# A layer of sliding-window attention and top-2 experts: routing by top-eight instructions, V and the last gates by other products, k spread by DMA, and a new order

**Trace summary.** The page is one execution under the profiler, slowest core; times in us unless marked ns, Lnnn a source line. Parts: engine busy times, 40 slices in busy tenths (PEclk is TensorE's granted clock), DMA queues, the critical chain, the costliest instruction groups (busy, mean ns, idle before and its releaser), DMA issues.

```text
span 390.7 us, 9879 instructions
## 1 busy us (share of the span) xinstructions
PE 324.3 (83%) x3536; PEld 250.3 (64%) x3536; DVE 277.2 (71%) x679; ACT 213.2 (55%) x443; POOL 200.3 (51%) x177
## 2 busy tenths in 40 slices
PE   3584579999899979997899989997999788986991
PEld 1453455677677756786677766775678666764681
DVE  1058429965799668984898579966898499858462
ACT  2926383566447764669356844776466933351141
POOL 5137111767168723775277716873377526760341
PEclk9688557999999999999999999999999999999898
DMA  5610010901064303801091206420360009000901
GB/s 154 256 27 3 0 55 20 226 4 56 1 158 93 81 0 73 172 26 54 3 218 23 81 0 154 91 81 0 78 140 26 1 5 216 4 27 5 215 0 54
DMA packets 21718, 28.16 MB, mean 72 GB/s; under 512 B 1920, under 2 KB 10816, under 8 KB 21696
## 3 DMA queue, kind: packets, MB, share of 16 engines
q1 hardware_dynamic: 21696, 27.86, 29.4%
HBM read 25.50 MB, written 2.36 MB: 71 GB/s over the span
## 4 chain that ended last, share of the span: by engine, by line
DVE 29%; PE 26%; ACT 23%; issue 15%; POOL 5%; DVEq 1%; DMA 1%; SPq 0%; ACTq 0%; POOLq 0%
ACT vbd L481 8%; PE pd L733 7%; ACT k_groups L451 5%; DVE pt L632 4%; DVE hid L607 4%; DVE sf L622 3%; ACT x L501 3%; PE m L826 3%; ACT th L427 2%; POOL sf L373 2%; DVE ga L600 2%; PE sc L783 2%; PE pg L690 2%; POOL p_prev L380 2%; PE m L770 2%
## 5 line engine op out<-in xcount | busy, mean ns | idle before, releaser
L387 POOL TENSOR_TENSOR hid<-hid,gate_rows 128x512 f32<-128x512 f32 x61 | 77.7, 1290 | 25.2 <-DMA gate_rows<-gates_scratch 17.5
L380 POOL TENSOR_TENSOR p_prev<-pt,alibi_prev 128x512 f32<-128x512 f32 x32 | 56.0, 1759 | 65.0 <-DVE pt L632 64.9
L783 PE MATMUL sc<-k_groups,q_heads 128*128 128x256 f32 (+1 forms) x256 | 65.9, 404 | 6.2 <-DVE sf L622 6.0
L427 ACT ACTIVATE th<-pg 128x512 f32<-128x512 f32 (+1 forms) x72 | 42.7, 593 | 44.7 <-PE pg L692 43.3
L733 PEld LDWEIGHTS pd<-wd,hid 128*128 128x128 f32 x512 | 64.2, 191 | 3.7
L733 PE MATMUL pd<-wd,hid 128*128 128x128 f32 x512 | 65.7, 275 | 0.0
L600 DVE SCALAR_TENSOR_TENSOR ga<-th,pg 128x512 f32<-128x512 f32 (+1 forms) x72 | 49.4, 685 | 18.3 <-ACT th L427 14.3
L373 POOL TENSOR_TENSOR sf<-sf,mx 128x512 f32<-128x512 f32 x32 | 33.6, 1048 | 55.6 <-DVE mx L626 55.6
L783 PEld LDWEIGHTS sc<-k_groups,q_heads 128*128 128x128 f32 x256 | 48.9, 205 | 17.0 <-issue 10.6
L607 DVE SCALAR_TENSOR_TENSOR hid<-ga,pu 128x512 f32<-128x512 f32 (+1 forms) x72 | 49.2, 683 | 15.0 <-PE pu L692 13.7
L690 PE MATMUL pg<-xh,wg_hi 128*128 128x512 f32 (+1 forms) x72 | 35.1, 487 | 13.8 <-DVE ga L600 8.4
(11 more groups left out here) (90 smaller groups left out, 553.4 us busy)
## 6 DMA issues: line engine op xcount, KB each, us to landing
gate_rows<-gates_scratch SPq DMA_DIRECT2D x32, 512.0 KB, 7.9
xtin<-in_xt SPq DMA_DIRECT2D x8, 256.0 KB, 8.1
xtv<-in_xt SPq DMA_DIRECT2D x8, 256.0 KB, 2.8
xin<-in_x SPq DMA_DIRECT2D x8, 256.0 KB, 3.1
out<-ob SPq DMA_DIRECT2D x8, 256.0 KB, 2.3
hid<-in_w_gate SPq DMA_DIRECT2D x1, 552.0 KB, 6.2
hid<-in_w_up SPq DMA_DIRECT2D x1, 544.0 KB, 6.1
wd<-in_w_down SPq DMA_DIRECT2D x1, 512.0 KB, 5.9
```

Source lines behind the costliest of these rows:

```text
L380: pool.tensor_tensor(p_prev[:, t % 2].rearrange("p g s w -> p (g s w)"), pt[:, t % 2].rearrange("p g s w -> p (g s w)"), alibi_prev[:, :], ...
L387: pool.tensor_tensor(hid[:, j, :], hid[:, j, :], gate_rows[:, j - 1, :], ALU.mult).then_inc(gated, 1)
L427: act.activation(th[0:rows, j % 2, :], pg[0:rows, :], ACT.Tanh, scale=0.5).then_inc(tanh_out, 1)
L783: last = pe.matmul(sc[:, s, :, k0:2 * W], q_heads[:, n].rearrange("p h w -> p (h w)"), k_groups[:, :, W * (n - 1) + k0:W * (n + 1)], start ...
```

**Timings so far.**

| what | us |
|---|---|
| measured time, median of 3 runs (lowest, highest) | 393.42 (393.36, 393.83) |
| the profiled execution: its time, its span | 392.49, 390.7 |
| busy in the span: TensorE, VectorE, ScalarE, GpSimd | 324.3, 277.2, 213.2, 200.3 |
| busy from 0 to 16 us: TensorE, VectorE, ScalarE, GpSimd | 7.24, 1.09, 8.60, 6.26 |
| busy from 16 to 58 us, the same | 26.11, 20.38, 23.98, 14.19 |
| busy from 348 to 391 us, the same | 28.51, 23.39, 10.79, 10.75 |
| mean granted clock of TensorE, of full speed | 0.943 |
| issue to landing of one quarter of the gates' way back (gate_rows), median | 7.9 |

**Reference program.**

```python
x = layernorm(x + attention(x, qkv_w, qkv_b, proj_w, proj_b))   # x: 8 x 512 x 128 f32, eps 1e-5, no scale or shift
out = layernorm(x + ffn(x, gate_w, gate_b, shared weights, expert weights))

def attention(x):                     # 16 heads of 8
    q, k, v = split(x @ qkv_w.T + qkv_b)
    s = q @ k.T * 8 ** -0.5 + slope[head] * (m - n)     # n: query, m: key
    s = where(n - 32 < m <= n, s, -inf)                 # causal, window of 32
    return (softmax(s) @ v) @ proj_w.T + proj_b

def ffn(x):                           # 16 experts of width 64, and one shared
    r = sigmoid(x @ gate_w + gate_b)                    # 16 values for each token
    values, experts = top_k(r, 2)                       # the lower number first where two are equal
    values /= sum(values)
    mlp = lambda x, g, u, d: (silu(x @ g) * (x @ u)) @ d
    return x + mlp(x, shared) + sum_i values[i] * mlp(x, expert[experts[i]])
```

**Modification.**

- Routing takes the two largest values and their places from VectorE's top-eight instructions (max and max_index, one for each tile of tokens) and builds the gates from them with one compare and multiply for each of the two and each tile; before, reductions and compares over all tiles did it.
- The small sums behind a norm's rstd and shift move from VectorE to GpSimd.
- The division behind the attention is done once for two tiles; the products' place in PSUM now holds two tiles.
- The product V is made of 64 small products that put each result in the rows where ScalarE's copy wants it, and four copies take the place of sixteen.
- k gets its bias in one ScalarE instruction, and four DMAs put its quarters into place; the first batch is placed as before.
- In the last turn alone the gates are spread over the partitions by eight products of TensorE with a matrix of ones and zeros: the odd ones are copied to SBUF by ScalarE for GpSimd, the even ones are read by VectorE from PSUM.
- The order of the steps is new in all three tables.

```diff
 TURN = dict(
-    PE=[("scores", 0), ("gate_w", 0), ("down", 5), ("logits_t",), ("scores", 1), ("down", 6), ("gate_w", 1),
-        ("up", 0), ("down", 7), ("gates_t",), ("gate_w", 2), ("scores", 2), ("up", 1), ("gate_w", 3), ("qk",),
-        ("pv", 0), ("up", 2), ("scores", 3), ("gate_w", 4), ("down", 8), ("up", 3), ("gate_w", 5), ("pv", 1),
-        ("down", 0), ("up", 4), ("pv", 2), ("gate_w", 6), ("down", 1), ("pv", 3), ("up", 5), ("heads_t",),
-        ("gate_w", 7), ("proj",), ("down", 2), ("down", 3), ("up", 6), ("v",), ("down", 4), ("up", 7),
-        ("gate_w", 8), ("up", 8), ("x1_t",)],
...
+    PE=[("scores", 0), ("gate_w", 0), ("logits_t",), ("down", 5), ("down", 6), ("up", 0), ("scores", 1),
+        ("down", 7), ("gate_w", 1), ("down", 8), ("up", 1), ("gates_t",), ("gate_w", 2), ("scores", 2),
+        ("down", 0), ("pv", 0), ("gate_w", 3), ("scores", 3), ("up", 2), ("gate_w", 4), ("qk",), ("down", 1),
+        ("pv", 1), ("gate_w", 5), ("up", 3), ("pv", 2), ("pv", 3), ("up", 4), ("gate_w", 6), ("heads_t",),
+        ("up", 5), ("proj",), ("up", 6), ("gate_w", 7), ("v",), ("down", 2), ("down", 3), ("up", 7), ("gate_w", 8),
+        ("down", 4), ("x1_t",), ("up", 8)],
...
 DRAIN = dict(
-    PE=[("down", 5), ("gate_w", 0), ("logits_t",), ("up", 0), ("down", 6), ("down", 7), ("gate_w", 1),
-        ("gates_t",), ("down", 8), ("up", 1), ("gate_w", 2), ("gate_w", 3), ("down", 0), ("up", 2), ("gate_w", 4),
-        ("up", 3), ("gate_w", 5), ("up", 4), ("down", 1), ("up", 5), ("down", 2), ("gate_w", 6), ("up", 6),
-        ("down", 3), ("gate_w", 7), ("up", 7), ("down", 4), ("gate_w", 8), ("up", 8)],
+    PE=[("gate_w", 0), ("up", 0), ("logits_t",), ("down", 5), ("down", 6), ("down", 7), ("down", 8), ("gate_w", 1),
+        ("gates_t",), ("gate_w", 2), ("up", 1), ("spread", 1), ("up", 2), ("gate_w", 3), ("spread", 2),
+        ("spread", 3), ("gate_w", 4), ("down", 0), ("up", 3), ("spread", 4), ("gate_w", 5), ("up", 4), ("down", 1),
+        ("gate_w", 6), ("spread", 5), ("up", 5), ("spread", 6), ("down", 2), ("gate_w", 7), ("up", 6), ("down", 3),
+        ("spread", 7), ("gate_w", 8), ("up", 7), ("spread", 8), ("down", 4), ("up", 8)],
...
-        pv = bank[:, 0:H * (HD + 1)].rearrange("p (h d) -> p h d", d=HD + 1)
+        pv = bank[:, 0:2 * H * (HD + 1)].rearrange("p (t h d) -> p t h d", t=2, d=HD + 1)
...
+        def gates_psum(j):
+            return (m0[:, :], m1[:, :])[j // 2 % 2] if j % 2 else \
+                sc[:, :, :, :].rearrange("p s g w -> p (s g w)")[:, N * (j // 2 % 2):N * (j // 2 % 2 + 1)]
...
+            def place_k(b):
+
+                sp.wait_ge(k_out, b + 1)
+                apart(sp)
+                sp.wait_ge(sc_mm, 4 * b)
+                apart(sp)
+                for g in range(G):
+                    r = slice(32 * g, 32 * (g + 1))
+                    sp.dma_start(k_groups[r, g, :], k[r, :]).then_inc(k_in, 16)
...
+            def normalise(ready, count, mv, rstd, shift, done, b):
+
+                pool.wait_ge(ready, count)
+                apart(pool)
+                pool.tensor_scalar(shift[:, :], mv[:, :, 0], -1.0, None, ALU.mult)
+                pool.tensor_scalar(rstd[:, :], mv[:, :, 1], EPS, None, ALU.add).then_inc(done, 1)
+                pool.wait_ge(done, 3 * b + 1)
+                pool.tensor_tensor(rstd[:, :], rstd[:, :], minus_half[:, :], ALU.pow).then_inc(done, 1)
+                pool.wait_ge(done, 3 * b + 2)
+                pool.tensor_tensor(shift[:, :], shift[:, :], rstd[:, :], ALU.mult).then_inc(done, 1)
...
-                        pool.wait_ge(gates_in[0 if j <= E // 4 else 1], 32 * bf + 32)
+                        if isinstance(bf, int) and bf == B - 1:
+                            pool.wait_ge(odd_out, j // 2 + 1)
+                        else:
+                            pool.wait_ge(gates_in[0 if j <= E // 4 else 1], 32 * bf + 32)
...
-                        pool.wait_ge(ln2, 4 * bo + 4)
-                        pool.tensor_tensor(rstd2[:, :], rstd2[:, :], minus_half[:, :], ALU.pow).then_inc(rstd2_done, 1)
-                        pool.wait_ge(rstd2_done, 2 * bo + 1)
-                        pool.tensor_tensor(shift2[:, :], shift2[:, :], rstd2[:, :], ALU.mult).then_inc(rstd2_done, 1)
+                        normalise(ln2, 2 * bo + 2, mv2, rstd2, shift2, rstd2_done, bo)
...
+                    if kind == "spread":
+                        j = step[1]
+                        act.wait_ge(odd_mm, j // 2 + 1)
+                        act.wait_ge(gated, (NC_ - 1) * bf)
+                        act.activation(gate_rows[:, j - 1, :], gates_psum(j), ACT.Copy).then_inc(odd_out, 1)
...
-                        if not first_pre:
-                            act.wait_ge(sc_mm, 4 * bp)
-                        for g in range(G):
-                            r = slice(32 * g, 32 * (g + 1))
-                            last = act.activation(k_groups[r, g, :], m1[r, :], ACT.Identity, bias=bqkv[r, 1:2])
-                        last.then_inc(k_out, 1)
+                        if first_pre:
+                            for g in range(G):
+                                r = slice(32 * g, 32 * (g + 1))
+                                last = act.activation(k_groups[r, g, :], m1[r, :], ACT.Identity, bias=bqkv[r, 1:2])
+                            last.then_inc(k_out, 1)
+                        else:
+                            if not (isinstance(bp, int) and bp == 1):
+                                act.wait_ge(k_in, K_IN * (bp - 1))
+                            act.activation(k[:, :], m1[:, :], ACT.Identity, bias=bqkv[:, 1:2]).then_inc(k_out, 1)
...
-                        for s in range(SBT):
-                            last = act.activation(
-                                vbd[W * h:W * (h + 1), :, :, h, 0:HD].rearrange("p (t s) g d -> p t s g d", s=SBT)[:, :, s],
-                                m1[W * s:W * (s + 1), :].rearrange("p (t g h d) -> p t g h d", t=T, h=HG, d=HD)[:, :, :, h],
-                                ACT.Copy)
-                        last.then_inc(v_out, 1)
+                        act.activation(vbd[W * h:W * (h + 1), :, :, h, 0:HD],
+                                       m1[W * h:W * (h + 1), :].rearrange("p (n g d) -> p n g d", n=SB, d=HD),
+                                       ACT.Copy).then_inc(v_out, 1)
...
-            def mean_and_variance(link, src, mv, var):
+            def mean_and_variance(link, src, stats, mv, done):
                 for t in range(T):
                     last = dve.bn_stats(stats[:, t, :], src[:, t, :])
                 link(last, alone=True)
                 for t in range(T):
                     last = dve.bn_aggr(mv[:, t, :], stats[:, t, :])
-                link(last)
-                link(dve.tensor_scalar(var[:, :], mv[:, :, 1], EPS, None, ALU.add))
-
-            def per_token(v):
-                return v.rearrange("p (t a) -> p t a", a=1).broadcast_to([128, T, E])
+                last.then_inc(done, 1)
...
-                link = chain(route, 16, b, first=4 * part)
-                e, v, eq, key, s1, v2, s2, sel, gates = (rt[:, n] for n in range(9))
-                m1_, k1, m2, k2, den, rd = (rs[:, n] for n in range(6))
-                ramps = ramp[:, :].rearrange("p (a e) -> p a e", a=1).broadcast_to([128, T, E])
+
+                link = chain(route, ROUTE, b, first=(0, 2, 4)[part])
+                e, v, first_, second = (rt[:, n] for n in range(4))
+                gates = rt[:, 4]
                 if part == 0:
                     link(dve.tensor_scalar(e, e, 1.0, None, ALU.add))
-                    link(dve.reciprocal(v, e))
-                    link(dve.tensor_reduce(m1_, v, AX.X, ALU.max))
-                    link(dve.tensor_tensor(eq, v, per_token(m1_), ALU.is_equal))
+                    link(dve.reciprocal(v, e), alone=True)
                 elif part == 1:
-                    link(dve.tensor_tensor(key, eq, ramps, ALU.mult))
-                    link(dve.tensor_reduce(k1, key, AX.X, ALU.max))
-                    link(dve.tensor_tensor(s1, key, per_token(k1), ALU.is_equal))
-                    link(dve.scalar_tensor_tensor(out=v2, in0=s1, scalar=-2.0, in1=v, op0=ALU.mult, op1=ALU.add))
-                elif part == 2:
-                    link(dve.tensor_reduce(m2, v2, AX.X, ALU.max))
-                    link(dve.tensor_tensor(eq, v2, per_token(m2), ALU.is_equal))
-                    link(dve.tensor_tensor(key, eq, ramps, ALU.mult))
-                    link(dve.tensor_reduce(k2, key, AX.X, ALU.max))
+                    for t in range(T):
+                        last = dve.max(top[:, t, :], v[:, t, :])
+                    link(last, alone=True)
+                    for t in range(T):
+                        last = dve.max_index(place[:, t, :], top[:, t, :], v[:, t, :])
+                    link(last)
                 else:
-                    link(dve.tensor_tensor(s2, key, per_token(k2), ALU.is_equal))
-                    dve.tensor_tensor(den, m1_, m2, ALU.add)
```

(155 more changed lines are left out.)

40 lines of the change are left out of this document (8 added, 32 removed).

**Predicted.** The steady turn was taken as bound mostly by TensorE, with at most some 4 us of gaps. From 393.4 us, 9 us saved over seven turns and 1.5 us added gave 386 us, range 375 to 396.

**Outcome.** Slower: a run takes 3.0% more time than it did.

The changed kernel takes 405.87 us (median of 4 runs, 404.21 to 410.62) against 393.39 us for the kernel before (393.07 to 393.83), a ratio of 1.0302 with a 95% interval of 1.0256 to 1.0348. Its profiled execution took 404.84 us, with a span of 402.8 us against 390.7.

What follows compares the result with a forecast made beforehand.

Steps and rivals of the forecast that it cites:

- the largest term: Seven full turns: a turn of about 41.1 us, 1.3 us less in each, 9 us saved.
- the remark that TensorE's gaps have to shrink: Full turn: TensorE then needs near 40 us, so its gaps must shrink by more than is added.
- the last turn, with its gates by TensorE: Drain: eight spreads of about 1.0 us, mostly inside 14 us of TensorE idle; 2 us lost, less a shorter gate wait.
- The turn: One steady full turn, bound mostly by TensorE: expected at about 41.1 us after the change, against 42.4 us.
- ScalarE's shorter copies: ScalarE in a full turn: V's copies fall from 4.5 to 2.7 us, k from 2.7 to about 0.7; 3.8 us removed.
- the start: Before the turns: about even, small products at a lower clock against shorter copies.
- V on TensorE: Full turn: V's 128 small instructions take 2.9 us in place of 1.1, so 1.8 us more on TensorE.
- The strongest way to the other side: TensorE is the real limit, added turn and drain products paid in full: 400 us; slower by over 0.2% had chance 0.16.

**Why the prediction was wrong.**

Forecast was 386 us with a range of 375 to 396, and the kernel took 405.87.

**The step that failed** is the largest term, 9 us saved over seven turns, 1.3 in each. It was worked out from the operations alone, with the remark that TensorE's gaps have to shrink. The new order of the steps had no term, so its waits and the clock behind them were put at nothing. By the profiles the seven turns took 7.5 us more than before, not 9 less. With the new operations in the old order, and the last gates by DMA, the kernel took 385.53 us: in the kernel as changed, the order and the last gates cost more than the operations gained.

**The main cause: one step in TensorE's order of the full turn.** Between the first gate product and the transposes of the logits stood a product down that needs nothing new. The change put it behind them. TensorE then idles 2.05 us in a turn for ScalarE's copy of the logits, in place of 1.14, and behind the gap the granted clock falls to 0.50 in three of five turns; two of these took 43.75 and 43.85 us against 42.4 before. With this one step back and all else as changed, the kernel took 396.22 us, 9.65 less. The same exchange alone, in the kernel before, raised it from 393.40 to 399.58 us.

**The second cause: the last turn, with its gates by TensorE.** This term was mis-sized: forecast were 1.5 us lost, and 5.9 were. The forecast priced the eight products rightly, at about 1 us each (measured 1.05), and then put most of their 8 us into some 14 us in which TensorE was idle in the last turn. But that idle time lay ahead of the gates, in waits for routing, and, 8.2 us of it, behind the last product, where no spread can stand. Between the two TensorE had gaps of 1.87 and 0.68 us. From the gates to the last product it now worked without a wait for 30.5 us, and the last stretch rose from 43.1 to 49.0 us. With the gates by DMA and the old order of the last turn the stretch was 43.2 us. By itself this edit took the time to 402.61 us, with runs that overlap those of the changed kernel (401.61 to 406.56 and 404.21 to 410.62); made beside the step back, it took it from 396.22 to 389.99 us. Products and order of the last turn weren't parted. The gates' way back by DMA took 7.9 us from issue to landing before, but no DMA stands on the chain of waits of the last 45 us, so there was little to win.

**The turn.** Forecast was 41.1 us, by ScalarE's shorter copies and in spite of 1.8 us more for V on TensorE. With the new operations in the old order the turn in the middle was 41.25 us, so this size nearly held. The copies were shorter, so the logits came earlier and the gap before their transposes vanished. Over all seven turns it was 5.9 us less, of the 9 forecast; another 1.5 us came from the start, which was taken as even. Which operation brought how much wasn't isolated.

**V on TensorE was mis-sized.** The 1.8 us came from 120 products behind the softmax in 2.7 us of busy time, 22 ns each. But 128 others of the same kind had their 2.8 us in the same stretch, each group between the other's instructions, so all 248 took about 2.8 us, 11 ns each. V's 128 small instructions took 1.3 us, 0.2 more than the large ones. The Trainium skill, "TensorEngine Tiling (Array Packing)", section "Key Properties", says that different tiles load weights and multiply in parallel; the trace fits that, with a mean of 198 ns for one instruction and 10 ns from one to the next.

**The strongest way to the other side** was put at 400 us, on the ground that TensorE's added work would be paid in full. Its sum took 0.6 us a turn, though, not the 1.8 it named; with 1.8 it gives 409 us. The side was right and the reason wrong for the turns: V's products grew by 0.2 us, and what was paid was waits and clock. It was right for the last turn.

The sum, by the runs, taken in this one order: the operations 7.9 us less; the rest of the new order 4.5 us more; the last turn 6.2 us more (396.22 less 389.99); the one step 9.65 us more. That is 12.5 us more than before. In another order the shares differ: the one step alone cost 6.2 us in the kernel before. What makes the 4.5 us wasn't isolated; the waits for gated values are 5.0 us there against 0.7, the longest of them (2.24 us, in the last full turn) with half clock behind it. Of the 9.65 us a share is the wait itself: the turns of the changed kernel that had the longer wait and no drop behind it took 42.12 and 42.22 us, and with the step back the same two took 41.69 and 41.48 us. In the kernel before, with the steps exchanged, the turn without a drop took 42.39 us, no more than 42.4, and those with one 1.3 us more.

**What to carry to other kernels.**

A new order is a change of its own: price each step that is moved by what it leaves TensorE with while a result travels through another engine, and keep a product that waits for nothing in each such place. A gap is worth more than its length where the granted clock falls behind it; read the clock in the microseconds after the longest gap of a turn. Idle time in a stretch is room for added work only if it lies behind what the work needs and ahead of what needs it. Groups of instructions that alternate share their busy time, so the time of one is that of both over the sum of their counts.

**What the hardware showed that was not expected.**

- The clock fell to 0.50 behind gaps of 2.0 to 2.1 us in the middle of dense work: behind 12 of 16 such gaps ahead of the transposes of the logits, in the three kernels that have them. Behind gaps of 1.1 to 1.2 us at the same place it stayed at 1.00, 16 times of 16.
- The same gap had either outcome within one execution. After, the gap of 2.10 us that ended at 228.82 us was followed by 0.50, and the one of 2.09 us that ended at 272.67 us by 1.00:

```profile
231.00:232.00 1.00, 1.00 (x6) 0.80 (x5) 0.74 (x8) 0.75 (x2) 0.00 (x0) 0.50 0.09 26
...
273.00:278.00 5.00, 5.00 (x35) 4.56 (x35) 4.30 (x23) 1.33 (x3) 1.09 (x1) 1.00 0.40 116
```

- A gap is not all that a drop can follow. In the last stretch after, TensorE had no wait from 363.8 us on, and yet the clock fell to 0.50 between 380 and 381 us and stayed there until 384. What brought this on stays open:

```profile
364.00:365.00 1.00, 1.00 (x5) 0.82 (x5) 0.87 (x2) 0.44 (x2) 0.00 (x0) 1.00 0.00 0
...
379.00:380.00 1.00, 1.00 (x3) 0.29 (x2) 0.68 (x1) 0.00 (x0) 0.74 (x1) 1.00 0.00 0
380.00:381.00 1.00, 1.00 (x7) 0.81 (x7) 0.01 (x1) 0.00 (x0) 0.00 (x0) 0.88 0.00 0
381.00:382.00 1.00, 1.00 (x5) 0.93 (x5) 0.00 (x0) 0.00 (x0) 0.00 (x0) 0.50 0.09 16
```

- The 128 small products of V, with 32 columns of weights each and four places in the array in turn, take 10 ns each.
